# Index tables for TensorE: packed words of four against unpacked rows of twelve

**Profile.** The page is one execution under the profiler, slowest core; times in us unless marked ns, Lnnn a source line. Parts: engine busy times, 40 slices in busy tenths (PEclk is TensorE's granted clock), DMA queues, the critical chain, the costliest instruction groups (busy, mean ns, idle before and its releaser), DMA issues. The chain is left out here.

```text
span 8171.7 us, 149163 instructions
## 1 busy us (share of the span) xinstructions
PE 5826.3 (71%) x31049; PEld 3517.6 (43%) x31055; DVE 3918.6 (48%) x13832; ACT 2078.9 (25%) x6254; POOL 2597.1 (32%) x3473
## 2 busy tenths in 40 slices
PE   1777772777776777776777777655777777677777
PEld 1555441444444444444555555433444444344443
DVE  6544441222222222221777777655555555655555
ACT  0222220111111111111444444432222222222222
POOL 0777771000000000000777777642222222222222
PEclk9655665555555555555555555555555555555555
DMA  7111118111110111100665555793111111000100
GB/s 181 40 39 38 39 37 47 33 32 33 32 33 25 33 32 33 32 32 28 149 147 146 145 146 145 124 103 62 51 50 47 51 50 47 29 32 32 33 32 28
DMA packets 709968, 500.09 MB, mean 61 GB/s; under 512 B 435165, under 2 KB 620966, under 8 KB 709800
## 3 DMA queue, kind: packets, MB, share of 16 engines
q1 hardware_dynamic: 579428, 444.43, 20.4%
q0 software_dynamic: 62464, 51.45, 5.5%
q10 hardware_dynamic: 68036, 3.70, 0.9%
HBM read 407.85 MB, written 91.05 MB: 61 GB/s over the span
## 5 line engine op out<-in xcount | busy, mean ns | idle before, releaser
L1441 POOL DMA_INDIRECT rels_rows<-table_r,rels_stage x1134 | 1135.3, 1001 | 3172.2 <-ACT rels_stage L1491 2862.5
L904 PE MATMUL sum_rows<-xp,sum_hot_t 128*128 x4536 | 1029.2, 304 | 502.1 <-issue 496.4
L964 DVE TENSOR_SCALAR sum_hot_d<-iota_b,edge 128x128 bf16<-128x128 bf16 x2268 | 392.8, 249 | 1590.6 <-PE sum_acc L918 1590.6
L1039 PE MATMUL sum_acc<-sum_msg,sum_hot_e 128*128 128x98 bf16 x3402 | 885.9, 260 | 46.3 <-issue 14.9
L904 PEld LDWEIGHTS sum_rows<-xp,sum_hot_t 128*128 128x128 bf16 x4536 | 473.4, 104 | 996.8 <-issue 593.5
L945 ACT CAST sum_msg<-sum_rows 128x441 bf16<-128x441 f32 x756 | 400.8, 530 | 1899.0 <-PE sum_rows L904 1899.0
L744 POOL DMA_INDIRECT sorted<-sort_edge,sort_at x816 | 783.1, 960 | 279.5 <-issue 249.3
L1468 PE MATMUL rels_acc<-rels_scaled,rels_hot_d 128*128 128x48 f32 x2268 | 527.5, 416 | 423.7 <-ACT rels_scaled L1503 421.5
L1041 PE MATMUL sum_acc<-sum_msg,sum_hot_e 128*128 128x49 bf16 x3402 | 749.5, 220 | 0.0
L1026 PE MATMUL sum_rows<-xp,sum_hot_t 128*128 x2268 | 516.4, 304 | 256.9 <-DVE sum_full L1159 153.3
L1468 PEld LDWEIGHTS rels_acc<-rels_scaled,rels_hot_d 128*128 128x128 f32 x2268 | 498.1, 330 | 453.1 <-issue 453.1
(11 more groups left out here) (343 smaller groups left out, 8378.3 us busy)
## 6 DMA issues: line engine op xcount, KB each, us to landing
sum_keys<-lane_row SPq DMA_DIRECT2D x504, 288.0 KB
rels_weights<-weight_row SPq DMA_DIRECT2D x189, 384.0 KB
rels_keys_s<-lane_row SPq DMA_DIRECT2D x189, 192.0 KB
rels_keys_d<-lane_row SPq DMA_DIRECT2D x189, 192.0 KB
sorted<-sentinel SPq DMA_DIRECT2D x9, 3528.0 KB, 28.9
gates<-rels_gate_out SPq DMA_DIRECT2D x189, 147.0 KB, 2.1
sum_full<-gates SPq DMA_DIRECT2D x378, 73.5 KB
rels_gate<-sorted SPq DMA_DIRECT2D x189, 144.0 KB
```

The lines of the kernel that those rows point to most:

```text
L904: last = pe.matmul(rows[b][:, c * WIDE:(c + 1) * WIDE], hot_t[h][q][:, b * UN + c, :], s.xp[:, bass.ds(tiles[c * Q + q], 1), :], start=q = ...
L964: last = dve.tensor_scalar(hot_d[h][:, c, :], s.iota_b[:, :], s.edge[:, bass.ds(i * TURN + (h * HALF + c), 1), LANE_D], None, ALU.is_equal)
L1039: pe.matmul(acc[:, bass.ds(place, PITCH)], hot_e[h][q][:, b * UN + c, :], msg[u][:, c, 0:PITCH], start=False, stop=False, skip_group_check ...
L1441: pool.indirect_dma_start(rows[h][:, u, :], None, d.table_r, bass.IndirectOffsetOnAxis(ap=stage[h][:, u:u + 1], axis=0)).then_inc(s_rows[h ...
```

**Starting point.**

| what | value |
|---|---|
| time before, median of 2 runs | 8179.42 us (8174.45 to 8184.4) |
| the profiled execution's own time | 8173.43 us |
| its span | 8171.7 us |
| PE busy | 5826.3 us, 71% |
| PEld busy | 3517.6 us, 43% |
| DVE busy | 3918.6 us, 48% |
| ACT busy | 2078.9 us, 25% |
| POOL busy | 2597.1 us, 32% |
| mean granted clock of PE | 0.526 |

**Reference program.**

```python
h = relu(layernorm(x)); x = x + sage(h, src, dst)        # two neighbour sums (mean), two dense steps
h = relu(layernorm(x)); x = x + relation(h, w1, src, dst, edge_type)   # rows of a table, by (src, type)
h = relu(layernorm(x)); x = x + gated(h, src, dst, ...)  # gathered by dst, summed into src
h = relu(layernorm(x)); x = x + softmax_sum(h, w1, src, dst)   # gathered by src, summed into dst
```

**Change tried.** The table gets rows of twelve 32-bit words, unpacked: eight for the blocks of a unit (six used) and four for its chunks (three used). There are four tables, one for each kind of pass, with the two parts shifted against each other, so that the row loaded in a step holds the fields of the unit gathered in that step and of the unit added in it. One load of twelve words a step fills one set of registers; the relation sums load two rows at once. The shifts and remainders are gone, each field is a register of its own. Each pass loads its table from DRAM when it starts.

```diff
-WORDS = 4
-TILE_BITS = 5
-PLACE_BITS = 12
+BLOCK_WORDS, CHUNK_WORDS = 8, 4
+ROW = BLOCK_WORDS + CHUNK_WORDS
+AHEAD = 2
+BACK = 3
+SPARE = 8
...
+                for table in (d.tab_sum, d.tab_soft, d.tab_gate, d.tab_rel):
+                    sp.dma_start(row_of(table[0:SPARE * ROW]), none[:, :]).then_inc(s_none, 16)
+                sp.wait_ge(s_none, 64)
+
+                for table, blocks_of, back_b, chunks_of, back_c in (
+                        (d.tab_sum, unit_s, 0, unit_o, AHEAD), (d.tab_soft, unit_s, 0, unit_o, AHEAD + BACK),
+                        (d.tab_gate, unit_p, AHEAD + BACK, unit_d, 0), (d.tab_rel, unit_s, 0, unit_d, 0)):
+                    rows = lambda back: table[back * ROW:(back + P * UC) * ROW].rearrange("(p c w) -> p c w", c=UC, w=ROW)
+                    sp.dma_start(rows(back_b)[:, :, 0:BLOCK_WORDS], blocks_of[:, :, :]).then_inc(s_out, 16)
+                    sp.dma_start(rows(back_c)[:, :, BLOCK_WORDS:], chunks_of[:, :, :]).then_inc(s_out, 16)
...
-def load_unit(s, pe, table, unit, slot):
-
-
-    pe.reg_load(s.unit_regs[slot * WORDS:(slot + 1) * WORDS], table[0:1, bass.ds(unit * WORDS, WORDS)])
-
-
-def unit_word(s, pe, slot, word):
-    return pe.snap(s.unit_regs[slot * WORDS + word], min_val=0, max_val=(1 << 30) - 1)
-
-
-def field(nc, value, n, bits, most):
-    if n:
-        value = value // (1 << n * bits)
-    return nc.s_assert_within(value % (1 << bits), 0, most, skip_runtime_bounds_check_because="the packed fields are tiles and places")
...
+def bring_table(sp, s, dram, done):
+
+    sp.dma_start(s.table[:, :], row_of(dram[0:P * UC * ROW])).then_inc(done, 16)
+
+
+def load_row(s, pe, row, rows=1):
+    pe.reg_load(s.unit_regs[0:rows * ROW], s.table[0:1, bass.ds(row * ROW, rows * ROW)])
+
+
+def tile_at(s, pe, n):
+
+    return pe.snap(s.unit_regs[n], min_val=0, max_val=TILES - 1)
+
+
+def place_at(s, pe, n):
+
+    return pe.snap(s.unit_regs[n], min_val=0, max_val=PLACE_MAX)
...
                 def gather(i, ahead, u):
                     b, h = u % 3, u // 3
-                    load_unit(s, pe, s.tabs[0], i * 6 + (ahead * 6 + u), u)
-                    tiles = src_tiles(nc, s, pe, u)
+                    load_row(s, pe, i * 6 + (ahead * 6 + u))
...
-                                             s.xp[:, bass.ds(tiles[c * Q + q], 1), :], start=q == 0, stop=q == Q - 1)
+                                             s.xp[:, bass.ds(tile_at(s, pe, c * Q + q), 1), :], start=q == 0, stop=q == Q - 1)
...
-                    places = dst_places(nc, s, pe, u)
                     for c in range(UN):
-                        place = places[c]
+                        place = place_at(s, pe, BLOCK_WORDS + c)
...
+                pe.wait_ge(s_tab, 16)
...
                 def spread_nodes(i, ahead, h):
                     unit = i * 6 + (ahead * 6 + h * 2)
-                    for n in range(2):
-                        load_unit(s, pe, s.tabs[0], unit + n, h * 2 + n)
-                    near = [tile for n in range(2) for tile in src_tiles(nc, s, pe, h * 2 + n)]
-                    own = [tile for n in range(2) for tile in dst_tiles(nc, s, pe, h * 2 + n)]
+                    load_row(s, pe, unit, 2)
...
-        s.unit_regs = [nc.tensor.alloc_register(f"unit{n}") for n in range(6 * WORDS)]
+        s.unit_regs = [nc.tensor.alloc_register(f"unit{n}") for n in range(2 * ROW)]
```

More of the change, by code:

```diff
@@ L363, in count_phase @@
         bank_i = sb("bank_i", [P, UC * UN * Q], I32)
-        bank_f = sb("bank_f", [P, UC * UN * Q])
+        d_place = sb("d_place", [P, UC * UN * Q])
+        s_place = sb("s_place", [P, UC * UN * Q])
         s_f = sb("s_f", [P, UC * UN * Q])
[L366 to L369, removed]
+        scaled = sb("scaled", [P, UC * UN * Q])
+        none = sb("none", [1, SPARE * ROW], I32)
+        unit_s = sb("unit_s", [P, UC, BLOCK_WORDS], I32)
+        unit_p = sb("unit_p", [P, UC, BLOCK_WORDS], I32)
+        unit_d = sb("unit_d", [P, UC, CHUNK_WORDS], I32)
+        unit_o = sb("unit_o", [P, UC, CHUNK_WORDS], I32)
         d_lin = sb("d_lin", [P, UC * UN], I32)
@@ L380, in count_phase @@
         s_fill = sem("fill")
+        s_none = sem("none")
         blocks = lambda t: t[:, :].rearrange("p (c n) -> p c n", n=UN * Q)
@@ L391, in _ @@
                 sp.wait_ge(s_tabs, 1)
-                for n in range(2):
-                    sp.dma_start(d.tabs[n].rearrange("(p w) -> p w", p=P), tab[n][:, :, :].rearrange("p c w -> p (c w)")).then_inc(s_out, 16)
+                for table in (d.tab_sum, d.tab_soft, d.tab_gate, d.tab_rel):
[7 more added lines that the diff above has]
+                    sp.dma_start(rows(back_c)[:, :, BLOCK_WORDS:], chunks_of[:, :, :]).then_inc(s_out, 16)
                 sp.dma_start(d.chunk_d.rearrange("(p w) -> p w", p=P), d_lin[:, :]).then_inc(s_out, 16)
-                sp.wait_ge(s_out, 48)
+                sp.wait_ge(s_out, 144)
             @block.tensor
@@ L417, in _ @@
                 dve.memset(blank[:, :], 0.0)
+                dve.memset(none[:, :], 0)
+                for tile in (unit_s, unit_p, unit_d, unit_o):
+                    dve.memset(tile[:, :, :], 0)
                 steps.done(dve.tensor_copy(iota_t[:, :], s.iota[:, 0:TILES]))
@@ L446, in _ @@
                 steps.done(dve.tensor_scalar(blk[:, :], blk[:, :], 1.0, None, ALU.subtract))
-                steps.done(dve.tensor_scalar(off_f[:, :], blk[:, :], 41.0, None, ALU.mult))
-                steps.done(dve.tensor_copy(blk_i[:, :], off_f[:, :]))
+                steps.done(dve.tensor_scalar(scaled[:, :], blk[:, :], 41.0, None, ALU.mult))
+                steps.done(dve.tensor_copy(blk_i[:, :], scaled[:, :]))
                 steps.done(dve.tensor_scalar(d_i[:, :], blk_i[:, :], 10, None, ALU.logical_shift_right))
@@ L452, in _ @@
                 steps.done(dve.scalar_tensor_tensor(s_f[:, :], d_f[:, :], -float(TILES), blk[:, :], ALU.mult, ALU.add))
-                for value, places, table, part in ((d_f, off_f, 0, 1), (s_f, bank_f, 1, 0)):
-                    steps.done(dve.tensor_scalar(places[:, :], value[:, :], 13.0, None, ALU.mult))
-                    steps.done(dve.tensor_copy(bank_i[:, :], places[:, :]))
+                per_chunk = lambda t: t[:, :].rearrange("p (c n q) -> p c n q", n=UN, q=Q)[:, :, :, 0]
+                for value, place in ((d_f, d_place), (s_f, s_place)):
+                    steps.done(dve.tensor_scalar(scaled[:, :], value[:, :], 13.0, None, ALU.mult))
+                    steps.done(dve.tensor_copy(bank_i[:, :], scaled[:, :]))
@@ L457, in _ @@
                     steps.done(dve.tensor_scalar(bank_i[:, :], bank_i[:, :], 6, None, ALU.logical_shift_right))
[L458 to L477, removed]
@@ L478, in _ @@
-                for n in range(2):
-                    pack(tab[n][:, :, UN], tiles, TILE_BITS)
+                    steps.done(dve.tensor_copy(place[:, :], bank_i[:, :]))
+                    steps.done(dve.tensor_scalar(place[:, :], place[:, :], float(512 - PER_BANK * PITCH), None, ALU.mult))
+                    steps.done(dve.scalar_tensor_tensor(place[:, :], value[:, :], float(PITCH), place[:, :], ALU.mult, ALU.add))
+                dve.tensor_copy(unit_s[:, :, 0:UN * Q], blocks(s_f))
+                dve.tensor_copy(unit_p[:, :, 0:UN * Q], blocks(s_place))
@@ L480, in _ @@
+                dve.tensor_copy(unit_d[:, :, 0:UN], per_chunk(d_f))
+                dve.tensor_copy(unit_o[:, :, 0:UN], per_chunk(d_place))
                 dve.tensor_copy(d_lin[:, :].rearrange("p (c n) -> p c n", n=UN), per_chunk(d_f)).then_inc(s_tabs, 1)
@@ L759, in keys_phase @@
         s_in = [sem(f"in{g}") for g in range(SEGS)]
-        s_turn, s_lanes, s_weight, s_tab = (sem(n) for n in ("turn", "lanes", "weight", "tab"))
+        s_turn, s_lanes, s_weight = (sem(n) for n in ("turn", "lanes", "weight"))
         s_out = [sem(f"out{r}") for r in range(RING)]
@@ L767, in _ @@
                     sp.dma_start(s.edge[:, g * SEG:(g + 1) * SEG, :], fields[:, g * SEG:(g + 1) * SEG, :]).then_inc(s_in[g], 16)
-                for n in range(2):
-                    sp.dma_start(s.tabs[n][:, :], row_of(d.tabs[n][0:UNITS * WORDS])).then_inc(s_tab, 16)
                 for g in range(SEGS):
@@ L777, in _ @@
                     sp.wait_ge(s_out[r], 48 * (SEGS // RING))
-                sp.wait_ge(s_tab, 32)
             @block.scalar
@@ L882, in neighbour_sums @@
         s_keys = [sem(f"keys{h}") for h in range(2)]
-        s_hot_t, s_hot_d, s_rows, s_msg, s_added, s_sum, s_step = (sem(n) for n in ("hot_t", "hot_d", "rows", "msg", "added", "sum", "step"))
+        s_hot_t, s_hot_d, s_rows, s_msg, s_added, s_sum, s_step, s_tab = (sem(n) for n in ("hot_t", "hot_d", "rows", "msg", "added", "sum", "step", "tab"))
         with nc.Block() as block:
@@ L886, in _ @@
             def _(sp):
+                bring_table(sp, s, d.tab_sum, s_tab)
                 with sp.Fori(0, TURNS) as i:
@@ L923, in turn @@
                     for u in range(6):
```

(35 more changed lines are left out.)

**Estimate beforehand.** The prediction took TensorE's instruction stream to bound the kernel in the neighbour sums. Its terms, 8179 - 450 (plain) - 150 (gated) - 80 (relation sums) + 15 (tables) + 300 (extra words), gave about 7815 us; it predicted 7800, range 7350 to 8500.

**After the run.** Faster: a run takes 2.9% less time than it did.

The changed kernel takes 7941.15 us (median of two runs, 7940.28 to 7942.03) against 8179.42 us: a ratio of 0.9709, 95% interval 0.9667 to 0.9750, so 2.9% faster. Span of the profiled execution: 7938.5 us.

What follows compares the result with a forecast made beforehand.

Steps and rivals of the forecast that it cites:

- That TensorE's instruction stream, not its array, sets the pace: Neighbour sums: TensorE bounds the kernel by its instruction stream; 0.66 us of a 3.10 us unit is idle with "issue" as reason.
- One register operation at 0.04 to 0.05 us, nine of them saved, 0.40 us a unit: Sum passes: 6 shifts and 9 masks go, register copies may come; 450 us saved in plain passes, 150 us in the gated.
- 0.2 us for eight extra words: Register load of each sum-pass unit: twelve words instead of four add 0.2 us over 1512 units, 300 us.
- The strongest rival, a cost for each word: Register loads: cost per word; at half the idle, 0.66 us more against 0.40 saved, ending about 8570 us; chance 0.3.
- the main sum: Whole kernel: 8179 - 450 - 150 - 80 + 15 + 300, about 7815 us; the 15 us is for writing and reading more tables.
- The relation sums at 80 us: Relation sums: a step waits 2.18 us for ScalarE whatever TensorE saves, so only 80 us of gain is counted.
- The total, 7800 us for 7941 us: Whole kernel: predicted 7800 us, range 7350 to 8500; faster by over 2% 0.63, within 2% 0.10, slower 0.27.
- a net 0.20 us a unit: Plain sum passes: 0.40 us saved on register operations less 0.2 us for eight extra words loaded.
- 300 us net: Four sum passes: 450 us and 150 us saved on field operations, less 300 us for the wider loads.

**Why the prediction was right, and where its sizes were wrong.**

The main cause of the 238 us gained is a small difference of two large terms on TensorE's instruction stream. Unpacked fields save 0.62 us in each plain unit (378 in each of three passes: two neighbour sums and the softmax sum), and the eight extra words of the load give 0.52 us of it back. In a unit of the gated sum, whose fields are as many, it is 0.58 and 0.38 us.

The two terms are taken apart by the changed kernel with only four of its twelve words loaded in the sum passes, which took 7231.92 us. In the neighbour sums a unit lasted 3.074 us before, 2.454 us with the new fields and a load of four, and 2.969 us with the load of twelve. The kernel before with a load of twelve took 3.591 us a unit, so the fields are worth 0.62 us at either width. Over all passes, by the spans of their gathers: three plain passes save 708 us by the fields (2323.8 - 1855.3 and 1141.4 - 902.0) and lose 584 us by the words (2244.7 - 1855.3 and 1096.1 - 902.0); the gated pass saves 220 and loses 142 us. That is 203 us net, with 45 us in the relation sums, and some 15 us lost at the start, the joints and the end.

Point by point:

- **That TensorE's instruction stream, not its array, sets the pace: right.** Nine remainders put back on the loaded fields, which add no instruction and no matmul, made a unit of the neighbour sums 0.301 us longer, and the kernel 8444.86 us.
- **One register operation at 0.04 to 0.05 us, nine of them saved, 0.40 us a unit: too small.** A remainder measured 0.033 us, but the saving was 0.62 us. What failed first was the count. In the built program the register operations of a field are fused into one instruction. Before, six divisions and eight remainders stood in the instructions of a plain unit, beside the multiplications and additions of the addresses; after, these 14 are gone, some 6.5 minima a unit have come, and the multiplications and additions are as many as before. The number of instructions hardly changed: six units of the neighbour sums have 171 instead of 174, weight loads aside. Eight remainders at 0.033 us are 0.27 us; the rest, 0.35 us, is left to six divisions and half a register move less, after the cost of the minima. By this sum a division cost more than a remainder, but no run measured it apart, and the 0.35 us stay open.
- **0.2 us for eight extra words: the term most off, 2.6 times too small.** They cost 0.515 us. With loads of 4, 8 and 12 words a unit lasted 2.454, 2.710 and 2.969 us: 0.064 to 0.065 us a word. The same eight words in the packed kernel, read by nobody, cost 0.517 us a unit and made it 8964.91 us. So the gap before the gather, which grew from 502.1 to 829.8 us over 756 units (0.43 us a unit), grew by the wider load, and not by the reuse of one set of registers: with the new fields and a load of four words it is 441.7 us.
- **The strongest rival, a cost for each word: right in kind, wrong in size.** It took half of the 0.66 us that TensorE idles before a gather for the load of four words, 0.083 us a word, set the 0.66 us of eight more against 0.40 us saved, and so ended slower, at 8570 us (about 8505 with the relation sums and tables of the main sum, which it left out). At the measured 0.065 us four words are 0.26 us (an estimate; no shorter load was run), and the fields saved more than was counted.
- **The relation sums at 80 us:** 45 us came. TensorE's idle time before their adds, nearly all put down to ScalarE, grew from 423.7 to 488.4 us. That a wait for ScalarE limits the gain was right, but TensorE's own field work counts there too: with one remainder put back on each field the relation sums took 1703.9 us, against 1658.5 with the change and 1703.6 before it.
- **The total, 7800 us for 7941 us:** both large terms were too small, the words by more. In the plain passes a net 0.20 us a unit was forecast (0.40 - 0.20), 0.105 us came (3.074 - 2.969). Over all four sum passes 300 us net were forecast and 203 came. The mechanism was named, but that the forecast was faster is in part luck: the saving as forecast and the words as measured (0.40 and 0.515 us) would have made plain units slower, and two errors in opposite directions kept the sign.

The Trainium skill ("Runtime: NRT & Kernel Launch", Instruction fetch mechanics) states about 200 ns for each register loaded, in bulk too (the page's loads come from HBM). That the price goes by the word agrees with these runs; the figure does not carry over, as a word cost 65 ns here, from SBUF, and the measurement decides. At 200 ns, by the page's figure, eight words would have cost 1.6 us a unit (an estimate), more than the gain of the fields, and the change would have been slower.

**What to carry to other kernels.**

Where operands are addressed by registers, price the loads of registers and the operations on them as work of the engine where its instruction stream sets the pace, and look at the idle time named "issue" and at the spacing of equal matmuls: a faster inside can come back as a longer gap. A packed table trades words against operations, so price both before choosing: here a word was worth two remainders. The row of twelve holds nine words that are used; the other three cost, at 0.065 us, some 290 us over the 1512 units of the four sum passes (an estimate; rows of nine were not run).

**What the runs showed of the hardware.**

- In the neighbour sums a load of registers from SBUF by TensorE cost 0.064 to 0.065 us of a unit for each word between 4 and 12 words, evenly, and as much in the packed kernel (0.517 us for eight words) as in the changed one (0.515 us).
- A remainder inside a fused register instruction cost 0.033 us there (0.301 us for nine), with no instruction added.
- In the gated sum of the changed kernel the smaller load paid only 0.375 us a unit: 0.252 us from twelve to eight words, but 0.124 us from eight to four. In the packed kernel, whose gated units are longer (1312.1 us over 378), eight words cost 0.512 us. So something else begins to set the pace when the load is small. With four words the page puts 143.9 of the 276.3 us of idle before these gathers down to VectorE; that VectorE is what sets the pace is not shown, since it has 201.0 of 418.8 us with twelve words too.

```profile
L1019 PE MATMUL sum_rows<-dp,sum_hot_t 128*128 x1134 | 220.3, 303 | 276.3 <-DVE sum_near L1154 143.9
```

```profile
L1010 PE MATMUL sum_rows<-dp,sum_hot_t 128*128 x1134 | 220.7, 303 | 418.8 <-issue 215.9 <-DVE sum_near L1144 201.0 <-DVE sum_hot_t L1117 1.9
```
